# Fused layer norm, attention and gated feed-forward: x loaded ahead of the weights, dense products in column halves, one signal for each unloaded bank

## What was changed

It has three parts.

- Head: the two loads of the first q and k weights wait for the second and third tile of x, and the load of the first v weights for the fourth; `posrow` is brought in as two rows in place of 128 partitions, on a cleared tile; the exponential of `log_xi` moves behind the transposes on ScalarE, its broadcast product behind the transposes on TensorE (into `psO`), and the tables behind the eviction of the first unit on VectorE.
- Dense products: each product with 128 weight columns becomes two with 64 columns each, on columns 0 to 63 and 64 to 127 of the array, with the same moving data.
- Unload: each of the two copies out of `psO` signals `v_oc`, and the next pair's first step waits for each bank by itself.

```diff
     def tensor_program(tensor):
-        tensor.wait_ge(v_const, 1)
-        tensor.wait_ge(a_invxi, 1)
-        tensor.matmul(psF[:, 512:528], ones1[:], invxi[:], start=True, stop=True).then_inc(pe_bc, 1)
         tensor.wait_ge(p_ident, 1)
...
             tr.then_inc(pe_xt, 1)
+        tensor.wait_ge(v_const, 1)
+        tensor.wait_ge(a_invxi, 1)
+        tensor.matmul(psO[:, 512:528], ones1[:], invxi[:], start=True, stop=True).then_inc(pe_bc, 1)
+
+        def halves(out, weights, moving, start, stop):
+
+            tensor.matmul(out[0:64, :], weights[:, 0:64], moving, start=start, stop=stop)
+            return tensor.matmul(out[64:128, :], weights[:, 64:128], moving, start=start, stop=stop)
...
-                        mm = tensor.matmul(out, wqk[:, lo:lo + 128],
-                                           xnT[:, i * 4096 + dt2 * 512:i * 4096 + dt2 * 512 + 512],
-                                           start=(dt2 == 0), stop=(dt2 == DT - 1))
+                        mm = halves(out, wqk[:, lo:lo + 128],
+                                    xnT[:, i * 4096 + dt2 * 512:i * 4096 + dt2 * 512 + 512],
+                                    dt2 == 0, dt2 == DT - 1)
...
-            if t == 0 and s > 0:
-                tensor.wait_ge(v_oc, NPAIR * c + p)
             for bank in range(2):
+                if t == 0 and s > 0:
+                    tensor.wait_ge(v_oc, 2 * (NPAIR * c + p) - 1 + bank)
...
     def scalar_program(scalar):
-        scalar.dma_start(posrow[:], c_row).then_inc(d_const, 16)
+        scalar.wait_ge(v_const, 1)
+        for k in range(2):
+            scalar.dma_start(posrow[64 * k:64 * k + 1, :], c_row).then_inc(d_const, 16)
         scalar.dma_start(trig[:], c_trig[:, 0:2 * CW]).then_inc(d_trig, 16)
-        scalar.wait_ge(v_const, 1)
-        scalar.wait_ge(d_const, 48)
-        scalar.activation(invxi[:], invxi[:], AF.Exp, bias=zeroc[0:1, 0:1],
-                          scale=-1.0).then_inc(a_invxi, 1)
...
         copy_transposed(3)
+        scalar.wait_ge(d_const, 64)
+        scalar.activation(invxi[:], invxi[:], AF.Exp, bias=zeroc[0:1, 0:1],
+                          scale=-1.0).then_inc(a_invxi, 1)
...
+        vector.memset(posrow[:], 0.0)
...
-            vector.tensor_copy(oc[:, 0:512], psO[:, 0:512])
+            vector.tensor_copy(oc[:, 0:512], psO[:, 0:512]).then_inc(v_oc, 1)
             vector.tensor_copy(oc[:, 512:1024], psO[:, 512:1024]).then_inc(v_oc, 1)
...
         for i in range(4):
-            if i == 1:
-                tables()
             if i < 3:
                 statistics(i + 1)
             normalize_x(i)
         for n in range(FIRST_UNITS):
+            if n == 1:
+                tables()
             evict(n, *todo[n])
...
-        load_qk(0)
         gpsimd.wait_ge(v_const, 1)
         gpsimd.affine_select(ident[:], ident[:], pattern=[[1, 128]], base=0,
                              channel_multiplier=-1, compare_op=ALU.is_equal,
                              fill=0.0).then_inc(p_ident, 1)
+        gpsimd.wait_ge(d_x[1], 16)
+        gpsimd.dma_start(wqk[:, 0:2048], w_qk[:, 0:2048]).then_inc(d_wqk[0], 16)
+        gpsimd.wait_ge(d_x[2], 16)
+        gpsimd.dma_start(wqk[:, 2048:4096], w_qk[:, 2048:4096]).then_inc(d_wqk[1], 16)
+        gpsimd.wait_ge(d_x[3], 16)
         gpsimd.dma_start(wv[:, 0:4096], w_v[:, 0:4096]).then_inc(d_wv[0], 16)
```

More of the change, by code:

```diff
@@ L45, in build_consts @@
     c["c_iota"] = iota.astype(np.float32)
-    row = np.zeros((128, CW), dtype=np.float64)
-    row[0] = row[64] = 8.0 * (CW - 1 - np.arange(CW))
+    row = 8.0 * (CW - 1 - np.arange(CW, dtype=np.float64)).reshape(1, CW)
     c["c_row"] = row.astype(ml_dtypes.bfloat16)
@@ L224, in build @@
     c_iota = nc.dram_tensor("c_iota", [128, 16], F32, kind="ExternalInput").ap()
-    c_row = nc.dram_tensor("c_row", [128, CW], BF16, kind="ExternalInput").ap()
+    c_row = nc.dram_tensor("c_row", [1, CW], BF16, kind="ExternalInput").ap()
     c_trig = nc.dram_tensor("c_trig", [128, NC * 2 * CW], BF16, kind="ExternalInput").ap()
@@ L383, in filler @@
                 out = psF[:, 512 * (n % 2):512 * (n % 2) + 512]
-                if n == 1:
-                    tensor.wait_ge(v_tab, 1)
                 if n >= 2:
@@ L408, in filler @@
                         lo = 4096 * k + dt2 * 512
-                        mm = tensor.matmul(out, xn_lhs(i, dt2), wv[:, lo:lo + 512],
-                                           start=(dt2 == 0), stop=(dt2 == DT - 1))
+                        mm = halves(out, xn_lhs(i, dt2), wv[:, lo:lo + 512],
+                                    dt2 == 0, dt2 == DT - 1)
                         if dt2 == DT - 1:
@@ L417, in filler @@
                     for dt2 in range(DT):
-                        mm = tensor.matmul(out[:, 0:GU], xn_lhs(i, dt2),
-                                           wgu[:, dt2 * GU:dt2 * GU + GU],
-                                           start=(dt2 == 0), stop=(dt2 == DT - 1))
+                        mm = halves(out[:, 0:GU], xn_lhs(i, dt2),
+                                    wgu[:, dt2 * GU:dt2 * GU + GU],
+                                    dt2 == 0, dt2 == DT - 1)
                         if dt2 == DT - 1:
@@ L429, in filler @@
                         lo = dt2 * D + 512 * k
-                        tensor.matmul(out, xn_lhs(i, dt2), wff[:, lo:lo + 512],
-                                      start=(dt2 == 0), stop=False)
+                        halves(out, xn_lhs(i, dt2), wff[:, lo:lo + 512], dt2 == 0, False)
                         yield
@@ L435, in filler @@
                     tensor.wait_ge(d_tg[i % 2], 16 * (i // 2 + 1))
-                    tensor.matmul(out, tgT[:, (i % 2) * ER:(i % 2) * ER + ER],
-                                  wvl[:, 512 * k:512 * k + 512],
-                                  start=False, stop=True).then_inc(pe_fill, 1)
+                    halves(out, tgT[:, (i % 2) * ER:(i % 2) * ER + ER],
+                           wvl[:, 512 * k:512 * k + 512], False, True).then_inc(pe_fill, 1)
                     yield
@@ L446, in filler @@
                         lo = p * D + 512 * k
-                        mm = tensor.matmul(out, QO[:, q:q + 128], wo[:, lo:lo + 512],
-                                           start=(p == 0), stop=(p == NPAIR - 1))
+                        mm = halves(out, QO[:, q:q + 128], wo[:, lo:lo + 512],
+                                    p == 0, p == NPAIR - 1)
                         if p == NPAIR - 1:
@@ L571, in log_den @@
             den = oc[:, 512:1024]
-            scalar.wait_ge(v_oc, m + 1)
+            scalar.wait_ge(v_oc, 2 * m + 2)
             scalar.activation(den, den, AF.Ln, bias=zeroc[:, 0:1], scale=1.0).then_inc(a_den, 1)
@@ L628, in tables @@
             vector.wait_ge(pe_bc, 1)
-            vector.tensor_copy(invxib[:], psF[:, 512:528]).then_inc(v_tab, 1)
+            vector.tensor_copy(invxib[:], psO[:, 512:528]).then_inc(v_tab, 1)
             vector.wait_ge(v_tab, 1)
```

## What the kernel has to compute

```python
xn = _layernorm(x)                       # (x - mean) / sqrt(var + 1e-5)
q, k, v = split_heads(xn @ w_qkv)        # 16 heads of 64
q, k = pi * rotate(q, k) + (1 - pi) * (q, k)          # half of the heads
bias = -e * |i - j| / exp(log_xi) + causal            # e = 1 for half of the heads
attn = softmax(q @ k.T * 64 ** -0.5 + bias)
s = (attn @ v) @ w_o
gate = softmax(xn @ gate_w.T)
ffn = xn @ weight.T + lora(xn, gate) / 16
y = x + s * silu(ffn)
```

## Baseline

| | before |
|---|---|
| time, median of 3 (lowest, highest) | 696.74 us (695.39, 696.75) |
| profiled execution, its own time | 697.04 us |
| span of its slowest core | 695.2 us |
| spans of all cores | 689.6 to 695.2 us |
| mean granted clock, by core | 0.980 to 0.985 |
| PE busy | 612.6 us (88%) |
| PE weight loads busy | 197.0 us (28%) |
| VectorE busy | 323.7 us (47%) |
| ScalarE busy | 443.1 us (64%) |
| chain that ended last, shares | PE 72%, DVE 11%, issue 8%, ACT 4%, DMA 4% |

### Profiler output for the unedited kernel

The page is one execution under the profiler, slowest core; times in us unless marked ns, Lnnn a source line. Parts: engine busy times, 40 slices in busy tenths (PEclk is TensorE's granted clock), DMA queues, the critical chain, the costliest instruction groups (busy, mean ns, idle before and its releaser), DMA issues.

```text
span 695.2 us, 11931 instructions; the slowest of 8 cores (689.6 to 695.2 us)
## 1 busy us (share of the span) xinstructions
PE 612.6 (88%) x3645; PEld 197.0 (28%) x3714; DVE 323.7 (47%) x649; ACT 443.1 (64%) x694; POOL 62.2 (9%) x147
## 2 busy tenths in 40 slices
PE   0497988789989899999999999999999999999955
PEld 0232333233222222222222223323322332333312
DVE  2539678674565523243252214434353544535344
ACT  0412432235757667777777789787877978888930
POOL 4000101000110110001010000100000000000100
PEclk9999999999999999999999999999999999999979
DMA  8996502240011000005106001111111111121005
GB/s 199 181 209 116 137 16 47 45 80 28 16 30 18 15 1 1 1 2 82 41 2 124 1 32 33 64 64 65 62 63 64 63 63 64 53 73 64 5 15 167
DMA packets 27390, 41.82 MB, mean 60 GB/s; under 512 B 16706, under 2 KB 16834, under 8 KB 26818
## 3 DMA queue, kind: packets, MB, share of 16 engines
q1 hardware_dynamic: 24880, 29.63, 15.0%
q0 software_dynamic: 2016, 11.03, 9.6%
q10 hardware_dynamic: 434, 0.40, 0.2%
HBM read 40.02 MB, written 8.39 MB: 70 GB/s over the span
## 4 chain that ended last, share of the span: by engine, by line
PE 72%; DVE 11%; issue 8%; ACT 4%; DMA 4%; DVEq 0%; POOL 0%; ACTq 0%; POOLq 0%; SPq 0%
PE psO L496 20%; PE psF L398 12%; PE psS L472 12%; PE psF L430 8%; PE psF L447 7%; PE psF L409 7%; PE psS L477 4%; DMA posrow<-c_row 2%; ACT P L594 2%; DVE oc L757 2%; DVE oc L756 2%; DVE rot L686 1%; DVE rot L691 1%; PE psF L436 1%; DVE VA L665 1%
## 5 line engine op out<-in xcount | busy, mean ns | idle before, releaser
L594 ACT ACTIVATE P<-psS,biast 128x512 bf16<-128x512 f32 (+3 forms) x320 | 179.2, 621 | 36.1 <-PE psS L477 34.8
L598 ACT ACTIVATE P<-psS,biasc 128x1024 bf16<-128x1024 f32 (+3 forms) x160 | 154.8, 980 | 46.7 <-PE psS L472 45.4
L398 PE MATMUL psF<-xnT,wqk 128*128 128x512 bf16 x485 | 133.7, 396 | 9.2 <-issue 3.4
L496 PE MATMUL psO<-P,VA 128*64 128x512 bf16 (+3 forms) x640 | 120.4, 372 | 18.2 <-DVE oc L757 16.1
L472 PE MATMUL psS<-QO,KT 64*128 64x512 bf16 (+3 forms) x640 | 114.6, 355 | 2.6 <-ACT P L598 1.2
L496 PE MATMUL psO<-P,ones 128*64 128x512 bf16 (+3 forms) x640 | 113.3, 349 | 0.0
L836 POOL TENSOR_SCALAR_AFFINE_SELECT P<-P 128x256 bf16<-128x256 bf16 x128 | 54.1, 423 | 578.2 <-ACT P L594 290.1
L496 PEld LDWEIGHTS psO<-P,VA 128*64 128x64 bf16 x640 | 35.6, 106 | 145.7 <-issue 145.0
L447 PE MATMUL psF<-wqk,QO 128*128 128x512 bf16 x244 | 65.7, 392 | 11.2 <-DVE QO L762 8.5
L430 PE MATMUL psF<-wqk,xnT 128*128 128x512 bf16 x239 | 66.2, 381 | 4.7 <-DVE wv L715 2.0
L573 ACT ACTIVATE oc<-oc,zeroc 128x512 f32<-128x512 f32 x32 | 23.1, 721 | 71.1 <-DVE oc L757 71.0
(11 more groups left out here) (75 smaller groups left out, 467.0 us busy)
## 6 DMA issues: line engine op xcount, KB each, us to landing
wv<-x SPq DMA_DIRECT2D x16, 512.0 KB, 3.4
y<-wv SPq DMA_DIRECT2D x32, 256.0 KB, 2.0
QO<-x SPq DMA_DIRECT2D x8, 512.0 KB, 4.7
wqk<-w_qk POOLq DMA_DIRECT2D x8, 512.0 KB, 32.0
KT<-x SPq DMA_DIRECT2D x8, 512.0 KB, 9.6
wv<-w_v POOLq DMA_DIRECT2D x2, 1024.0 KB, 34.8
wqk<-w_ffT POOLq DMA_DIRECT2D x1, 2048.0 KB, 15.5
wqk<-w_o POOLq DMA_DIRECT2D x1, 2048.0 KB, 15.8
```

The lines of the kernel that those rows point to most:

```text
L398: mm = tensor.matmul(out, wqk[:, lo:lo + 128], xnT[:, i * 4096 + dt2 * 512:i * 4096 + dt2 * 512 + 512], start=(dt2 == 0), stop=(dt2 == DT ...
L496: mm = tensor.matmul(psO[64 * k:64 * k + 64, 512 * bank + pre:512 * bank + 512], v_weights(t, p, k) if bank == 0 else ones64[:], P[:, lo + ...
L594: ac = scalar.activation(dst[:, k, pre:512], src[:, k, pre:512], AF.Exp, bias=biast[:, b:b + 1], scale=0.125)
L598: scalar.activation(dst[:, :, pre:512], src[:, :, pre:512], AF.Exp, bias=biasc[:, 0:1], scale=0.125).then_inc(a_exp, 1)
```

## On the chip

Run time went down by 5.4%.

The kernel after takes 658.68 us (median of 4; 658.42 to 659.78), the kernel before 696.36 us in the same comparison. The ratio is 0.9464, with a 95% interval of 0.9448 to 0.948: 37.7 us less. Of the five executions of one kernel further down (the first weights chained behind x, nothing else) one took 734.02 us, with the cores of one half of the chip at a granted clock of 0.891 to 0.928 in place of 0.98, and its median is taken without it.

What follows compares the result with a forecast made beforehand. The prediction took TensorE, busy for 88% of the span, to bound the kernel. From 696.7 us it took 10.5 for the head, 14 for the halves and 3 for the unload: 669 us, range 653 to 688.

Steps and rivals of the forecast that it cites:

- TensorE sets the pace: Whole kernel: TensorE busy 88% of the span, 72% of the last-ending chain; time cut from its list or head comes off nearly whole.
- Head, -10.5 us forecast: Before the first dense product: x loaded alone gives 12 us, moved tables may give 1.5 us back; later weights cause no stall.
- Halves, 26 us gained: Dense products: removing a 0.10 us change from 128 to 64 columns in 320 steps saves up to 32 us, 26 expected.
- Halves, 12 us paid: Some 1,184 wide products: 0.24 us a pair, not 0.216, would cost 28 us if all paid; 12 us charged.
- net -14 us for halves: Dense products: 26 us saved on changes of shape less 12 us for slower pairs.
- Unload, -3 us forecast: TensorE idles 16.1 us for the second copy; V pair between the copies saves 0.24 us per waiting place, about 3 us.
- The slow side, 703 us: Column halves take 0.26 us or more in a row (-32 + 52 us), late weights return most head gain; slower 0.10.

## Afterwards

### Why the prediction was right, and where its sum was off

The main cause of the 37.7 us is the halved dense products, and in them the removed change of shape. With all dense products as column halves and nothing else, the kernel took 671.59 us beside 696.05 us: 24.5 us. The changes at the head alone gave 9.7 us (686.36 us), and a signal for each of the two copies out of `psO` alone 3.1 us (692.99 us). Together that is 37.3 us, so the three parts add up and none hides another.

- **TensorE sets the pace, so time out of its list comes off the end.** Right. VectorE and ScalarE stayed busy for 324.9 and 440.9 us (323.7 and 443.1 before), and the stretch from the first to the last copy out of `psO` shrank by 30.3 us. With halves alone it shrank by 26.3 us, with the signals alone by 3.9 us. Not quite whole: with halves alone TensorE waited 27.3 us for other engines in that stretch, for 23.9 us before.
- **Head, -10.5 us forecast: x arrives alone, dense products start at about 20 us, the moved tables give 1.5 us back.** It was 9.7 us with the changes at the head alone. The first dense product started at 20.90 us in place of 32.36 us. The tables between the first two evictions gave part back, as expected: a product waited 1.02 us for an eviction behind them. The later weights caused no loss: in that kernel the time from the first to the last second copy was 592.5 us for 593.2.
- **Halves, 26 us gained: a change from weights of 128 to weights of 64 columns costs 0.10 us once a step, and column halves remove it.** Right in mechanism. The product ahead of V takes 0.32 us to the next start before and 0.22 us after, and a step with two dense pieces takes 1.09 us from its first dense product to the next scores before, and 0.99 us after.
- **Halves, 12 us paid: a pair of halves may be slower in a row than a whole product.** This is the step that failed, and the net -14 us for halves with it: 24.5 us were measured. I took the 0.24 us from the start of the products with V to that of the products with ones as a sign that a pair of column products may be slower than one whole product (0.216 us), and charged part of it to the wide products. The trace after shows that 0.24 us belongs to the first pair after a change of shape alone: 0.24, then 0.22, then 0.21 us. V itself moved from 0.24 to 0.21 us once the dense halves stood ahead of it, so the first pair has moved and not become more. In a row, four pairs from 41.63 to 42.49 us take 0.215 us each. With this term near zero the sum would have been 657 us, beside 658.68 measured.
- **Unload, -3 us forecast: with a signal for each copy the products with V run between the two copies.** 3.1 us alone. TensorE's wait for the copies fell from 16.1 us to 9.4 us for the first and 1.9 us for the second.
- **The slow side, 703 us.** Its sum is not right. With 0.26 us a pair (-32 + 52 us) and 3 us for the unload, 703 us comes out only if the head keeps all of its 10.5 us; with most of them lost it is about 710 us. The count behind it is rough too: 1,184 wide products, where the kernel has 1,312 with 512 moving columns. Neither mattered, as halves in a row cost nothing.

What the halves are good for was open between three readings: each half is cheaper, only the product right ahead of V counts, or only the number of changes of shape counts. With only the last dense piece of each step as halves, V had the wanted neighbour and the step as many changes as before, and the kernel took 695.84 us beside 696.05. With only that last piece whole and all others as halves, most steps have two changes more than with halves throughout and one more than before, and it took 725.34 us beside 695.71. Of the three readings only the count of changes explains both.

What happens inside such a change stays open. In a row the loads for the next product are recorded at the start of the running one (the loads for V at 361.70 us, V at 361.92 us, in the kernel after); behind a change they are recorded with their own product, after the whole 0.31 us (302.58 and 302.59 us, in the kernel before). So a load is no longer hidden there, and it takes 0.11 us, which would fit the 0.10 us; that the array has to empty first, as the Trainium skill, TensorEngine Tiling (Array Packing), section Key Properties, says of a change of mode, would fit too, and no run here tells the two apart.

### What to carry to other kernels

When products of different shapes alternate on TensorE, count the changes of shape (128x128, 128x64, 64x128), not only the products: each cost about 0.10 us here, half as much as a product of 512 columns. Give a filler product the shape of its neighbours on at least one side, and do it for the whole run of them: changing only the one next to the border moved the cost and gained nothing (695.84 us beside 696.05). Judge it by the distance between starts, as the durations of overlapping products (0.38 us) tell nothing of the rate.

At the head, look for a small constant on the way of the first tile: `posrow`, of 128 KB and first used at 56.0 us, held ScalarE until 16.78 us. With the first weights chained behind the tiles of x and nothing else it held it until 11.30 us, so the weights' transfers had delayed it. That gave 3.9 us, and all of the changes at the head 9.7 us.

### What the runs showed of the hardware that was not expected

Two column halves with the same moving data, issued as four instructions (two loads, two products), run as fast as one whole product: 0.21 to 0.22 us a pair in a row, beside 0.216 us. The loads are no cheaper for being smaller. In the kernel before, loads of 128 columns for these products have a median of 98 ns, and in the kernel with halves and nothing else of the change the loads of 64 columns have 110 ns (first and second row; ns, lowest/median/highest):

```profile
L398 PEld LDWEIGHTS psF<-xnT,wqk x512: 95/98/152, 32.3 to 362.8; 128*128 128x128 bf16 x171
...
L383 PEld LDWEIGHTS psF<-xnT,wqk x512: 106/110/177, 30.7 to 351.4; 128*64 128x64 bf16 x171
```

The Trainium skill, TensorEngine Tiling (Array Packing), section Restrictions, says that column tiling turns off the fast weight load. The trace agrees as far as it can: half the columns take no less time. It costs nothing here: the loads of the two halves start together and take 0.11 us each, and the products in a row start 0.216 us apart, so there is room for them behind the running ones. With fewer moving columns they might not be; no run here tried that.
